# Dense attention stages moved into the loop over groups, and row one-hots of ten nodes by one comparison

### What does this kernel compute?

```python
def _gat_conv(x, src, dst, W, al, ar, b, act):
    z = (x @ W).reshape(N, H, F)                       # H = 4, F = 64
    el, er = jnp.sum(z * al, axis=-1), jnp.sum(z * ar, axis=-1)
    e = jax.nn.leaky_relu(el[src] + er[dst], 0.2)
    m = jax.ops.segment_max(e, dst, num_segments=N)
    ex = jnp.exp(e - m[dst])
    alpha = ex / jax.ops.segment_sum(ex, dst, num_segments=N)[dst]
    out = jax.ops.segment_sum(z[src] * alpha[..., None], dst, num_segments=N) + b
    return act(out)
h = _gat_conv(x, src, dst, W1, al1, ar1, b1, jnp.tanh).mean(axis=-2)
x = _layernorm(x + _gat_conv(h, src, dst, W2, al2, ar2, b2, lambda v: v).mean(axis=-2))
...
msg = h[src] + (edge_attr @ We + be)                   # in the last part
agg = jax.ops.segment_sum(msg, dst, num_segments=n_nodes) + h
```

### What does the change do?

- The dense stage runs inside the loop over groups, one block behind, in steps that are spread over the groups (0 to 5) of the next block on TensorE, VectorE and ScalarE. Aggregates of a block stay in SBUF for it. Layer 0 writes a second table block by block. The last block's steps follow the loop.
- The denominators get matmuls of their own, the bias goes in as a row of the weights, and a tiny addend at the evacuation stands for the former maximum with 1e-30. The matmuls that only kept TensorE busy are gone.
- Row one-hots of a window come from one comparison of two tensors (3x128 values) and not from three with a scalar operand.
- Edge-feature sums take 15 accumulating matmuls a group (10 columns each) and one copy; before, 5 matmuls and a combination of three parts by ScalarE and VectorE.
- The terms per node follow the second loop by themselves, evacuated in turn by VectorE and ScalarE.
- Blocks are redone from memory if a window has overflowed (over 384 edges); the same conditional form that the former corrections have.

```diff
-        def one_hots(d, slot, rec, key, c):
-
-            v.tensor_scalar(col_oh[:, slot, c, :], iota_key, key, None, ALU.is_equal)
-            return v.tensor_scalar(row_oh[:, slot, c, 2, :], iota_lo, rec[:, c * REC + 1:c * REC + 2], None, ALU.is_equal)
+        def one_hots(d, slot, rec, keys_):
+
+            for c in range(CH):
+                v.tensor_scalar(col_oh[:, slot, c, :], iota_key, keys_[:, c:c + 1], None, ALU.is_equal)
+            low = rec.rearrange("p (c r) -> p c r", r=REC)[:, :, 1]
+            return v.tensor_tensor(row_oh[:, slot, :, 2, :], bc(iota_lo, 1, CH), bc(low, 2, P), ALU.is_equal)
...
-                if w == WG - 1:
-                    sums = group_sums((b if n >= 0 else b - 1) * NG + g)
-                    for c in range(1, CH):
-                        last = v.scalar_tensor_tensor(sums, seg_chunks[:, c], own_chunk[:, c:c + 1], sums, ALU.mult, ALU.add)
-                        d.drain()
-                    d.sem_inc(s("seg_evacuated"), 1)
-
             def adjacency(b, n):
                 g, w = owner(layer, n)
 
                 wait_some(d, s("adj_psum"), windows_before(layer, b, n - (OHS - 1)))
-                for c in range(CH):
-                    last = one_hots(d, n % OHS, rec_sl[:, g, w, :], ckey[:, g, w * CH + c:w * CH + c + 1], c)
+                last = one_hots(d, n % OHS, rec_sl[:, g, w, :], ckey[:, g, w * CH:(w + 1) * CH])
                 last.then_inc(s("onehot_made"), 1)
+
+            def dense(b, g):
+
+                if g == 1:
+                    d.wait_ge(s("gat_den"), b + (layer * B + 1))
+                    reciprocals(d)
+                    d.drain().then_inc(s("gat_rec"), 1)
+                if g == 2:
+                    d.wait_ge(s("gat_psum"), b + (layer * B + 1))
+                    normalise(d)
+                    d.drain().then_inc(s("gat_y"), 1)
+                    if layer == 1:
+                        heads_sum(d)
+                        add_heads(d, b)
+                        d.drain()
+                if g == 3 and layer == 0:
+                    d.wait_ge(s("gat_tanh"), b + 1)
+                    wait_some(d, s("gat_hT"), b)
+                    heads_sum(d)
+                    d.drain().then_inc(s("gat_h"), 1)
+                    d.wait_ge(s("table_stored"), b * 16 + 16)
+                    mean(d)
+                if g == 5 and layer == 0:
+                    d.wait_ge(s("gat_v"), b + 1)
+                    logit_parts(d, b)
+                    d.drain().then_inc(s("gat_xt"), 1)
...
+                    if not first(b):
+                        dense(b - 1, g)
                     d.wait_ge(rows_loaded[g], b * ROWS + ROWS * (layer * B + 1))
...
+                if not first(b):
+                    dense(b - 1, NG)
...
+            for g in range(NG + 1):
+                dense(B - 1, g)
...
+        def reciprocals(d):
+
+            v.reciprocal(srec, gat_den)
+
+        def normalise(d):
+
+            v.tensor_tensor(yv, gat_sum.rearrange("p (k f) -> p k f", f=F), bc(srec, 2, F), ALU.mult)
+
+        def heads_sum(d):
+
+            halves_ = yv.rearrange("p (i h) f -> p i (h f)", i=2)
+            two = halves_[:, :, 0:2 * F]
+            v.tensor_tensor(two, two, halves_[:, :, 2 * F:4 * F], ALU.add)
+            d.drain()
+            v.tensor_tensor(hm, two[:, :, 0:F], two[:, :, F:2 * F], ALU.add)
+            d.drain()
+
+        def add_heads(d, b):
+
+            own = x_sb[:, bass.ds(b * 2, 2), :]
+            v.scalar_tensor_tensor(own, hm, 1.0 / H, own, ALU.mult, ALU.add)
+
+        def mean(d):
+
+            v.tensor_scalar(xt_two[:, :, 0:F], hm, 1.0 / H, None, ALU.mult)
+
+        def logit_parts(d, b):
+
+            e = gat_v.rearrange("p (t k) -> p t k", k=2 * H)
+            v.tensor_copy(xt_two[:, :, F + 1:XC], e[:, :, 0:H])
+            v.tensor_copy(er_sb[:, bass.ds(b * 2, 2), :], e[:, :, H:2 * H])
...
+        def per_node_vector(d):
+
+            for b in range(0, B, 2):
+                d.wait_ge(s("pn_psum"), b + 1)
+                v.tensor_copy(per_node[:, 2 * b:2 * b + 2, :], pn_sum(b)).then_inc(s("pn_evac"), 1)
...
         def seg_mms(out, ef_slot, w, oh):
-            return mm(out, lhsT=ef_sl[:, ef_slot, w, :], rhs=flat(oh), start=True, stop=True)
+
+            for c in range(CH):
+                last = mm(out, lhsT=ef_sl[:, ef_slot, w, c * EF:(c + 1) * EF], rhs=oh[:, c, :], start=(c == 0), stop=(c == CH - 1))
+            return last
...
             def aggregate(b, g):
 
                 n = b * NG + (ng + g)
+                wait_some(pe, s("win_evac"), n)
+                for x in summed_with(layer, g):
+                    pe.wait_ge(adj_loaded[x], b * (16 * WG) + 16 * WG)
+                    for k in range(WG):
+                        last = seg_mms(seg_sum[:, k * WN:(k + 1) * WN], built_before(layer, x), k, coh[:, x, k * CH:(k + 1) * CH, :])
+                    last.then_inc(adj_used[x], 1)
                 pe.wait_ge(s("exp_made"), n + 1)
-                wait_some(pe, s("win_evac"), n)
                 for w in range(WG):
                     last = agg_mms(agg_sum[:, w * WH:(w + 1) * WH], g, w)
                 last.then_inc(s("win_psum"), 1)
 
             def adjacency(b, n):
                 g, w = owner(layer, n)
-                i = built_before(layer, g)
-                if w == WG - 1:
-                    pe.wait_ge(adj_loaded[g], b * (16 * WG) + 16 * WG)
                 pe.wait_ge(s("adj_evacuated"), windows_before(layer, b, max(0, n - 2)))
                 pe.wait_ge(s("rows_weighted"), windows_before(layer, b, n + 1))
                 wb, cb = pair(n)
-                if w == WG - 1:
-                    for k in range(WG):
-                        last = seg_mms(seg_sum[:, k * CH * WN:(k + 1) * CH * WN], i, k, coh[:, g, k * CH:(k + 1) * CH, :])
-                    last.then_inc(adj_used[g], 1)
                 adj_window_mms(n % OHS, wb[:, 0:T * WN], cb[:, 0:T * WN]).then_inc(s("adj_psum"), 1)
 
+            def dense(b, g):
+
+                n = b + layer * B
+                if g == 0:
+                    pe.wait_ge(s("win_evac"), b * NG + (ng + NG))
+                    if layer == 0:
+                        wait_some(pe, s("gat_xt"), b)
+                    den_mms().then_inc(s("gat_den"), 1)
+                if g == 1:
+                    pe.wait_ge(s("gat_rec"), n + 1)
+                    gat_mms().then_inc(s("gat_psum"), 1)
+                if g == 3 and layer == 0:
+                    pe.wait_ge(s("gat_h"), b + 1)
+                    transpose_mm().then_inc(s("gat_hT"), 1)
+                if g == 4 and layer == 0:
+                    pe.wait_ge(s("gat_hTc"), b + 1)
+                    logit_mm().then_inc(s("gat_v"), 1)
+
+            pe.wait_ge(s("wgat_loaded"), 32 * (layer + 1))
+            pe.wait_ge(s("vw_two_made"), 1)
             for b in rounds(pe, B):
                 for g in range(NG):
                     todo = list(steps_of(layer, g))
                     for n in todo:
                         adjacency(b, n)
+                    if not first(b):
+                        dense(b - 1, g)
                     aggregate(b, g)
+            for g in range(NG):
+                dense(B - 1, g)
             pe.wait_ge(s("adj_evacuated"), windows_before(layer, B, 0))
...
+        def head_slices():
+
+            for half in range(2):
+                for h in range(H):
+                    yield half * H + h, h, gst[:, h, half * NT:(half + 1) * NT]
+
+        def den_mms():
+
+            for k, h, part_ in head_slices():
+                last = mm(gat_den[:, k:k + 1], lhsT=part_, rhs=wgat[:, h, F:AGG], start=True, stop=True)
+            return last
+
+        def gat_mms():
+
+            for k, h, part_ in head_slices():
+                last = mm(gat_sum[:, k * F:(k + 1) * F], lhsT=part_, rhs=wgat[:, h, 0:F], start=True, stop=True)
+            return last
+
+        def transpose_mm():
+
+            return mm(gat_tr, lhsT=hm.rearrange("p i f -> p (i f)"), rhs=ident[0:NT, 0:NT], start=True, stop=True)
+
+        def logit_mm():
+
+            return mm(gat_v, lhsT=hT, rhs=vw_two, start=True, stop=True)
...
+        def per_node_tensor(pe):
+
+            pe.wait_ge(s("we_made"), 1)
+            for b in range(B):
+                if b >= 4:
+                    pe.wait_ge(s("pn_evac_act" if b % 2 else "pn_evac"), (b - 4) // 2 + 1)
                 for half in range(2):
+                    last = mm(pn_sum(b)[:, half, :], lhsT=seg_t[:, (2 * b + half) * NT:(2 * b + half + 1) * NT], rhs=we, start=True, stop=True)
+                last.then_inc(s("pn_psum"), 1)
...
             def finish(b, g):
 
                 group = b * NG + g
-                act.wait_ge(win_stored[g], b * 16 + 16 * B * layer)
                 act.wait_ge(s("win_psum"), group + (ng + 1))
-                act_(gst[:, g], agg_sum.rearrange("p (n h) -> p h n", h=H), ACT.Copy).then_inc(s("win_evac"), 1)
-                act.wait_ge(s("win_evac"), group + (ng + 1))
```

(156 more changed lines are left out.)

214 lines of the change are left out of this document (50 added, 164 removed).

### What did one profiled run look like?

One profiled execution on the slowest core, in us unless ns is written; L12 is line 12 of the kernel. 1 busy time (PEld: TensorE's weight loads), 2 busy tenths in 40 slices (PEclk: granted clock), 3 DMA queues, 4 the chain that ended last, 5 costly groups with the idle time before them and its releaser, 6 DMA issues.

```text
span 6607.4 us, 115069 instructions
## 1 busy us (share of the span) xinstructions
PE 4183.0 (63%) x28861; PEld 2784.7 (42%) x28861; DVE 3868.0 (59%) x12512; ACT 2169.6 (33%) x6191; POOL 3354.1 (51%) x3352
## 2 busy tenths in 40 slices
PE   1666666565666674545455555455699888887875
PEld 1333333333333352222232222233477676776764
DVE  4787777777777755666666666676711111224444
ACT  0555555555555513334343443344100000000000
POOL 4777777777777607777777777776000000000000
PEclk9777777777777786666666676666899999999998
DMA  5565665665655524555555555555399898999876
GB/s 98 159 173 169 172 172 159 173 172 160 174 169 162 164 76 117 146 149 147 141 156 137 144 150 148 144 153 144 130 396 416 328 416 333 415 412 401 359 319 270
DMA packets 913220, 1391.11 MB, mean 211 GB/s; under 512 B 481527, under 2 KB 661905, under 8 KB 896598
## 3 DMA queue, kind: packets, MB, share of 16 engines
q1 hardware_dynamic: 576475, 878.02, 38.0%
q0 software_dynamic: 128976, 222.12, 14.2%
q10 hardware_dynamic: 207462, 287.87, 12.7%
HBM read 1014.17 MB, written 373.27 MB: 210 GB/s over the span
## 4 chain that ended last, share of the span: by engine, by line
DVE 20%; DMA 19%; issue 16%; POOL 14%; PE 12%; ACT 7%; DVEq 4%; SPq 4%; ACTq 3%; POOLq 1%
POOL arena L819 14%; DMA arena<-adj_w_d 9%; DMA arena<-adj_c_d 5%; ACT arena L1956 4%; PE bank L1821 3%; PE bank L1822 3%; PE bank L1825 2%; DMA arena<-msg_d 2%; DMA msg_d<-arena 2%; DVE arena L1164 2%; DVE arena L1079 1%; DVE arena L1033 1%; ACTq L2005 1%; SPq L534 1%; DVE arena L1034 1%
## 5 line engine op out<-in xcount | busy, mean ns | idle before, releaser
L819 POOL DMA_INDIRECT arena<-table_d,arena x3136 | 3220.7, 1027 | 1199.9 <-issue 1111.7
L1671 PE MATMUL bank<-arena 128*128 128x500 f16 x3750 | 1276.5, 494 | 1464.6 <-DVE arena L1115 958.5
L1671 PEld LDWEIGHTS bank<-arena 128*128 128x128 f16 x3750 | 434.3, 124 | 2091.0 <-issue 1516.4
L1956 ACT ACTIVATE arena<-arena 128x128 f16<-128x128 f16 x3750 | 1120.9, 397 | 45.9 <-DVE arena L1034 44.8
L1821 PE MATMUL bank<-arena 125*128 125x250 f16 x3750 | 867.9, 276 | 168.5 <-DMA arena<-adj_w_d 123.2
L1822 PE MATMUL bank<-arena 125*128 125x250 f16 x3750 | 864.1, 275 | 0.0
L1692 PE MATMUL bank<-arena 128*65 128x40 f32 x7500 | 553.2, 244 | 316.1 <-ACT arena L2003 295.9
L2030 ACT ACTIVATE arena<-arena 128x600 f32<-128x600 f32 x250 | 175.7, 703 | 1645.0 <-DVEq L1166 1640.4
L1692 PEld LDWEIGHTS bank<-arena 128*65 128x65 f32 x7500 | 536.5, 155 | 425.3 <-ACT arena L2030 411.6
L1033 DVE TENSOR_SCALAR arena<-arena 128x500 f16<-128x500 f16 x1875 | 686.3, 366 | 43.6 <-issue 27.3
L1673 PE MATMUL bank<-arena 128*128 128x500 f16 x1875 | 642.0, 461 | 0.0
(11 more groups left out here) (260 smaller groups left out, 3995.7 us busy)
## 6 DMA issues: line engine op xcount, KB each, us to landing
arena<-adj_w_d SPq DMA_DIRECT2D x720, 625.0 KB, 10.6
arena<-adj_c_d SPq DMA_DIRECT2D x345, 625.0 KB, 11.1
adj_w_d<-arena ACTq DMA_DIRECT2D x125, 1250.0 KB
arena<-msg_d SPq DMA_DIRECT2D x1250, 103.5 KB
msg_d<-arena POOLq DMA_DIRECT2D x196, 552.0 KB
adj_c_d<-arena ACTq DMA_DIRECT2D x125, 625.0 KB
arena<-table_d,arena POOLq DMA_INDIRECT x3136
arena<-in_edge_features ACTq DMA_DIRECT2D x625, 51.0 KB
```

The source lines that it names most:

```text
L819: g_.indirect_dma_start(ring[:, i, k * XC:(k + 1) * XC], None, table_d, bass.IndirectOffsetOnAxis(ap=row_idx[:, j * BK + k:j * BK + k + 1] ...
L1671: mm(wb, lhsT=row_oh[:, slot, c, i, :], rhs=col_oh[:, slot, c, :], start=(c == 0 and i == 0), stop=(c == CH - 1 and i == 1))
L1956: last = act_(row_oh[:, slot, c, i, :], row_oh[:, slot, c, 2, :], ACT.Copy, scale=rec[:, c * REC + 2 + i:c * REC + 3 + i])
```

### How long did it take before?

| | |
|---|---|
| median of 3 runs (lowest, highest) | 6635.85 us (6611.64, 6636.54) |
| profiled execution, its own time | 6609.22 us |
| its span | 6607.4 us |
| PE, DVE, ACT, POOL busy | 4183.0, 3868.0, 2169.6, 3354.1 us |
| granted TensorE clock, mean | 0.791 |
| loop of layer 0, about | 180 to 2326 us |
| first dense stage | 2326 to 2477 us |
| loop of layer 1, about | 2477 to 4628 us |
| second dense stage, degrees, layer norm | 4628 to 4789 us |
| VectorE comparison or addition of 128x600 f32 with two tensors | 780 to 793 ns |

### Did it help?

New time over old: 0.9623, so faster.

| | before | changed |
|---|---|---|
| median (lowest, highest) of 8 runs each | 6626.41 us (6610.93, 6638.01) | 6375.09 us (6368.98, 6377.99) |
| ratio, 95% interval | 1 | 0.9623 (0.9608 to 0.9638) |
| span of the profiled execution | 6607.4 us | 6374.3 us |
| PE, DVE, ACT, POOL busy | 4183.0, 3868.0, 2169.6, 3354.1 us | 4341.4, 3745.0, 2159.3, 3302.1 us |

The kernel became 3.8% faster, as was forecast, by 251 us on the medians and 233 us between the profiled executions. The milestones of the two traces say where the 233 us lie. All times are from the start of the span; a stage ends where the next begins.

The account below looks back on a forecast made before the run. Both loops were taken to be bound by the gathers GpSimd issues, so only work outside them counted. The terms 6636 - 136 - 95 + 25 gave about 6430 us, likeliest 6425 us, range 6350 to 6500.

Parts of the forecast that it names:

- The gathers bound both loops, so moved work is nearly free: Both loops over groups: GpSimd's 1,568 gathers per layer take some 2,110 us, so work moved in costs nearly nothing.
- 136 us from the first dense stage: Between the last aggregation of layer 0 and layer 1's first gather: 151 us would shrink by 136 us.
- The remaining chain and store: After loop 0: the last block's ten short dependent steps and a small store, estimated at 15 us.
- 95 us from the second: Between loop 1 and the first convolution: 25 blocks with edge sums would shrink from 130 us, saving 95 us.
- The stages that stay: Behind loop 1: degrees and layer norm about 30 us, last block and 50 matmuls with evacuation some 35 us.
- The mark: End of the second dense stage: the prediction placed the first convolution at 4788.8 us, 161 us after 4628.1.
- Work saved in the loops brings nearly nothing: Both loops: relieving VectorE, as with row one-hots falling from three of 284 ns to about 0.5 us, gains almost no time.
- 25 us lost to stretched gathers: Both loops: 25 us charged for the new comparison and the dense operations, beside which gathers might stretch.
- The loops' term: Both loops together: a charge of 25 us added to the forecast time.
- The feared case: Loops: edge-sum matmuls and dense waits delay in-order engines 2 us per group, about 6900 us; chance of over 0.5% slower 0.04.

### Why was the prediction right, and where its terms were off?

**The main cause.** The kernel is faster because two dense stages that stood alone between loops now run inside loops that wait for GpSimd's gathers. The gap between the last aggregate of layer 0 and the first gather of layer 1 shrank from 151.5 to 18.5 us. The stretch behind loop 1, up to the second half of the first convolution's first block, shrank from 160.7 to 76.5 us. Together that is 217 of the 233 us between the profiled executions. The one comparison for a window's row one-hots, put alone into the kernel before, gave 51 us (6570.56 against 6621.72 us) and left the first gap at 152.1 us. So of the 251 us between the medians 40 to 50 are the comparison's, and about 200 those of the rest, nearly all of it the dense stages.

**"The gathers bound both loops, so moved work is nearly free": right, and shown for layer 1.** With the dense steps taken out of loop 1 the kernel took 6389.67 us, no less than the changed kernel's 6375.09. With the comparison issued twice, 138 us more of VectorE work in loop 1, the loop grew by 14 us, while VectorE's waits for messages fell from 297 to 79 us. For layer 0 it is right with a small margin. With the one comparison and the dense stage still outside, loop 0 ended at 2282.7 us; with the dense steps in it, at 2281.1. But there the doubled comparison added 207 us of work (233 with its drains) and 142 us of time, so VectorE had only some 65 to 90 us to spare.

**"136 us from the first dense stage": right.** It was 133. The remaining chain and store were put at 15 us and took 18.5: 12.0 for the last block's steps and 6.6 for the store to land.

**"95 us from the second": 84 were measured.** The stages that stay were put at 65 us. The last block and the products per node took 35.8 us, as forecast. Degrees and two layer-norm halves took 41 us, not 30. The mark was also misread: the matmul at 4788.8 us of before is not the first of the convolutions. The first starts at 4772.3 us, and this one begins the second half. With its counterpart in the changed kernel, 4548.25 us, the difference is the same 84 us for either mark.

**"Work saved in the loops brings nearly nothing" and "25 us lost to stretched gathers": wrong in sign.** This is the step that failed. The prediction was right that the new comparison is one of those that hold a gather up. But it charged for that alone, and not for the old comparisons, which held gathers up more. All 3,136 gathers of each kernel can be read for this. Undisturbed, a gather takes 0.944 us. If an operation that holds gathers up is under way 0.13 us after its start, the gather ends 0.82 us after that operation. Of the addition that takes the penalties (L1059, 128x600 f32, two tensors), 167 gathers of the kernel before met all but its first 0.15 us, and all of them ended 0.81 to 0.83 us behind it. Of the new comparison, 115 gathers of the changed kernel met the later part (from 0.3 us on), and all of them ended 0.81 to 0.85 us behind it, 1.09 us long in the mean. These rows are of two such gathers, the first in the changed kernel, the second with the comparison issued twice (start, length):

```profile
1717.76 0.54 DVE L1055 TENSOR_TENSOR arena<-arena 128x384 f16<-128x384 f16 x1
1718.03 1.08 POOL L832 DMA_INDIRECT arena<-table_d,arena  x1 [0.30 <-issue]
```

```profile
2758.32 0.56 DVE L1057 TENSOR_TENSOR arena<-arena 128x384 f16<-128x384 f16 x1
2758.41 1.28 POOL L832 DMA_INDIRECT arena<-table_d,arena  x1 [0.32 <-issue]
```

The 67 gathers that met the comparison's first 0.2 us lost nearly nothing (0.953 us in the mean). Comparisons with a scalar held gathers up as well. The next rows are a stretch with row and column one-hots in turn, first before and then changed:

```profile
1508.50 0.34 DVE L1033 TENSOR_SCALAR arena<-arena 128x500 f16<-128x500 f16 x1
1508.60 1.06 POOL L819 DMA_INDIRECT arena<-table_d,arena  x1 [0.30 <-issue]
1508.76 0.25 DVE L1034 TENSOR_SCALAR arena<-arena 128x128 f16<-128x128 f16 x1
```

```profile
1508.73 0.86 DVE L1053 TENSOR_SCALAR arena<-arena 128x500 f16<-128x500 f16 x3
1508.95 0.94 POOL L832 DMA_INDIRECT arena<-table_d,arena  x1 [0.30 <-issue]
1509.51 0.55 DVE L1055 TENSOR_TENSOR arena<-arena 128x384 f16<-128x384 f16 x1
1509.98 0.86 DVE L1053 TENSOR_SCALAR arena<-arena 128x500 f16<-128x500 f16 x3
1510.20 0.94 POOL L832 DMA_INDIRECT arena<-table_d,arena  x1 [0.30 <-issue]
```

Summed over layer 0, gathers took 155 us more than 0.944 us each before, and 111 us more in the changed kernel. These 44 us are nearly all of the 45 us by which loop 0 became shorter. Those that met one-hots lost 43 us before (347 gathers) and 11 us after (365 gathers); with the three scalar comparisons put back they lost 40 us. The other 12 us are at the long f32 operations, which did not change. So nearly as many gathers meet one-hots as before, but most at a harmless moment. In the changed kernel the one-hots of one window follow those of the last after 1.249 us in the median, exactly as one undisturbed gather follows another, so that the gathers beside them keep their place. With the comparison issued twice that round takes 1.94 us, and the gathers that met one-hots lost 52 us in layer 0. That the equal rounds are the reason is argued from this and was not tried by itself.

The comparison therefore shortened the very thing that bounds the loop. In layer 0, with three windows a group, gathers of 700 to 2200 us fell from 1041 to 1016 ns, and the loop by 45 us. With the three scalar comparisons put back into the changed kernel, they were at 1040 ns and loop 0 was 50 us longer. VectorE's busy time in loop 0 was 1663 us in both kernels, so relief of VectorE is not what shortened it.

The Trainium skill, in "SBUF — State Buffer", section "SBUF: two separate sides", says that VectorE and GpSimd share a pair of ports under an exclusive lock. VectorE holds it in a two-port mode, or with two SBUF inputs against a GpSimd instruction that reads SBUF, and the other then waits for the whole instruction. The trace agrees for the long f32 additions of two tensors and for the new comparison, behind whose end the gathers end 0.81 to 0.85 us; the comparison's first 0.2 us are an exception to the whole instruction. Which mode the scalar comparisons ran in no trace shows.

**Not foreseen: loop 1 grew by 22 us.** GpSimd's stores wait 31 us for gathers to land, against 2 us before. The wait stays with the dense steps of that loop taken out (41 us), with the aggregates not stored (32), with the first table read instead (28), and with the three scalar comparisons back (21 us). With the comparison issued twice it falls to 15 us, and with the one comparison alone in the kernel before it is 2 us. So it belongs to another part of the change, perhaps the edge sums; this is open.

By its terms the prediction took 206 us off. Between the profiled executions it was 233: the loops gave 48 us more than forecast (23 gained, not 25 lost), the two dense stages 3 and 11 us less, and the rest of the kernel took 7 us more. The medians lie 18 us further apart than the spans, and the forecast began from a median of 6636 us, 10 above the later one; so 6425 us came out 50 us too high, inside the range of 6350 to 6500. The loops' term alone is 48 of these 50 us; that the other errors nearly cancel is luck. The feared case, in-order engines held up by edge sums and dense waits, did not come: those waits exist, 7.6 us a block on VectorE in layer 1, but they only replace waits for messages.

### What carries over to other kernels?

When one engine's issue rate bounds a loop, look for whole stages that stand alone between such loops: work placed inside is free up to the slack of the other engines, and one doubled instruction measures that slack (65 to 90 us in one loop here, over 100 in the other). A cheaper instruction on an engine that is not the bottleneck can still shorten the loop, through what it does to the bottleneck's instructions beside it. Read their mean length, not only the busy time that was saved.

### What did the runs show of the hardware?

- A gather issued by GpSimd (128 rows, indices in SBUF) takes 0.944 us alone. It waits for these VectorE operations of two SBUF tensors if they are under way 0.13 us after its start, and ends 0.82 us behind them: it then took up to 1.52 us at the f32 addition of 128x600 that takes the penalties, and up to 1.12 us at the later part of an f16 comparison of 3x128. A gather that meets the first 0.2 us of that comparison took 0.953 us.
- To group gathers by the operation that overlaps them most hides this: in layer 0 of the changed kernel the 171 gathers that the new comparison overlaps most take 0.949 us in the mean, because those it delays lie mostly beside what follows it. What counts is the operation that is under way when the gather needs it.
- Busy time overstates what small VectorE instructions cost. Three comparisons of 0.28 us and one of 0.55 us differ by 0.3 us in busy time, but those of 0.28 us overlap their neighbours: three windows of one-hots took from 1508.07 to about 1512.2 us before and from 1507.48 to 1511.3 after, 0.1 us a window.
